# Graph one's LayerNorm ahead of the relu split on GpSimd, and a last projection in f32r

## The edit

Graph one's residual adds, statistics and LayerNorm move to earlier steps, and on GpSimd the LayerNorm stands before the split of graph two's first relu. GpSimd then also splits the relu of parts 0 and 1 of the last group into high and low f32r halves, and TensorE projects tiles 0 to 2 of that group by three f32r products where it had one fp32 product; tile 3 keeps the fp32 product. Some other pieces move by a step or more. The diff, cut:

```diff
@@ TensorE
             def project_out_last(t):
-                pe.wait_ge(s_t_relu, part_of(t) + 1)
-                pe.matmul(y_tile(t), relu_t[:, 1, cols(t)], w_in[:, 3, 1, :], start=False,
-                          stop=True).then_inc(s_t_y, 1)
+                if t == NT - 1:
+                    pe.wait_ge(s_t_relu, part_of(t) + 1)
+                    pe.matmul(y_tile(t), relu_t[:, 1, cols(t)], w_in[:, 3, 1, :], start=False,
+                              stop=True).then_inc(s_t_y, 1)
+                else:
+                    pe.wait_ge(s_t_rlo, part_of(t) + 1)
+                    for n, (rp, wp) in enumerate(((relu_hi, w_hi), (relu_hi, w_lo), (relu_lo, w_hi))):
+                        last = pe.matmul(y_tile(t), rp[:, 1, cols(t)], wp[:, 3, 1, :], start=False, stop=(n == 2))
+                    last.then_inc(s_t_y, 1)
...
# steps of TensorE, graph one: project_v(0,0,0,0) 2 -> 1, project_v(0,1,1,0) 5 -> 6,
#   project_v(0,1,1,1) 9 -> 8, project_qk(1,0,0) 11, 12 -> 10, 11, attend(0,0,(1..3)) 23 -> 24
# steps of TensorE, graph two: spread_rden(0,1) 3 -> 4, project_out_whole(2) 13 -> 14,
#   project_out_whole(3) 17 -> 16, spread_rden(1,0) 22 -> 20, attend(1,0,(0,)) 19 -> 17,
#   attend(1,0,(1..3)) 23 -> 22, spread_part(0) 24 -> 23, spread_part(1) 28 -> 27,
#   attend_part(1) 30 -> 28, project_out_tile(0) 28 -> 29
# steps of ScalarE, graph one: high_qk(0,1) 0 -> 1, high_qk(1,1) 3 -> 2, copy_v(0,0,0) 11 -> 10,
#   take_qk(1,0) 19 -> 17, take_qk(1,1) and copy_rden(0,0) 25 -> 26
# steps of ScalarE, graph two: copy_v(1,1,0) 7 -> 2, copy_rden(0,1) 7 -> 6,
#   copy_part_rden(0) 28 -> 26, copy_part_rden(1) 31 -> 28
# steps of VectorE, graph one: low_qk(0,1) 3 -> 2, low_qk(1,1) 5 -> 7, invert(0,0) 20 -> 21,
#   relu(0,0) 26 -> 27
@@ VectorE, graph two
-                        if s == 2:
+                        if s == 1:
                             invert(0, 1)
...
-                        if s == 20:
+                        if s == 17:
                             add_residual(0)
-                        if s == 26:
+                        if s == 19:
                             add_residual(1)
-                        if s == 26:
+                        if s == 23:
                             node_stats(0)
                             node_stats(1)
-                        if s == 26:
+                        if s == 23:
                             node_stats(2)
-                        if s == 26:
+                        if s == 24:
                             node_stats(3)
-                        if s == 27:
+                        if s == 26:
                             relu(1, 0)
-                        if s == 28:
+                        if s == 24:
                             node_mean_var()
@@ GpSimd
+            def split_part(p):
+                pool.wait_ge(s_t_relu, p + 1)
+                pool.tensor_copy(relu_hi[:, 1, nodes(p)], relu_t[:, 1, nodes(p)]).then_inc(s_t_rhi, 1)
+                pool.wait_ge(s_t_rhi, p + 1)
+                pool.tensor_tensor(relu_lo[:, 1, nodes(p)], relu_t[:, 1, nodes(p)],
+                                   relu_hi[:, 1, nodes(p)].bitcast(F32), ALU.subtract).then_inc(s_t_rlo, 1)
...
             widen(1, 0)
-            pool.wait_ge(s_y, 2)
-            split_relu(2)
             pool.wait_ge(s_aggr, NT)
             start_met(pool.tensor_scalar(var_eps[0][:], mean_var[0][:, :, 1], EPS, None, ALU.add)).then_inc(s_ve, 1)
             pool.wait_ge(s_ve, 1)
             pool.tensor_tensor(rstd[0][:], var_eps[0][:], minus_half[:], ALU.pow).then_inc(s_rstd, 1)
             pool.wait_ge(s_rstd, 1)
             for t in range(NT):
                 start_met(pool.tensor_scalar(out_sb[:, t, :], z[:, t, :], mean_var[0][:, t, 0:1],
                                              rstd[0][:, t:t + 1], ALU.subtract, ALU.mult)).then_inc(s_norm, 1)
+            pool.wait_ge(s_y, 2)
+            split_relu(2)
+            split_part(0)
+            split_part(1)
```

More of the change, by code:

```diff
@@ L172, in build @@
         s_t_relu = sem("s_t_relu")
+        s_t_rhi = sem("s_t_rhi")
+        s_t_rlo = sem("s_t_rlo")
         s_t_y = sem("s_t_y")
@@ L527, in _ @@
                             project_v(0, 0, 0, 1)
-                        if s == 5:
+                        if s == 6:
                             pe.wait_ge(s_qklo, 4)
                             project_v(0, 1, 1, 0)
-                        if s == 9:
+                        if s == 8:
                             project_v(0, 1, 1, 1)
-                        if s == 11:
+                        if s == 10:
                             pe.wait_ge(s_vc, 1)
@@ L540, in _ @@
                             project_qk(1, 0, 0, work_ps[:, 0, :], (0,))
-                        if s == 12:
+                        if s == 11:
                             project_qk(1, 0, 0, work_ps[:, 0, :], (1,))
@@ L570, in _ @@
                             attend(0, 0, (0,))
-                        if s == 23:
+                        if s == 24:
                             attend(0, 0, (1,))
-                        if s == 23:
+                        if s == 24:
                             attend(0, 0, (2,))
-                        if s == 23:
+                        if s == 24:
                             attend(0, 0, (3,))
@@ L590, in _ @@
                     else:
-                        if s == 3:
+                        if s == 4:
                             pe.wait_ge(s_vc, 3)
@@ L616, in _ @@
                             project_out_whole(1)
-                        if s == 13:
+                        if s == 14:
                             pe.wait_ge(s_rden, 2)
                             project_out_whole(2)
-                        if s == 17:
+                        if s == 16:
                             project_out_whole(3)
-                        if s == 22:
+                        if s == 20:
                             pe.wait_ge(s_z, 1)
                             spread_rden(1, 0)
-                        if s == 19:
+                        if s == 17:
                             copied(1, GS)
@@ L632, in _ @@
                             attend(1, 0, (0,))
-                        if s == 23:
[L634 to L640, removed]
+                        if s == 22:
+                            attend(1, 0, (1,))
+                        if s == 22:
+                            attend(1, 0, (2,))
+                        if s == 22:
+                            attend(1, 0, (3,))
+                        if s == 23:
                             pe.wait_ge(s_z, 2)
@@ L646, in _ @@
                             attend_part(0, (2, 3))
+                        if s == 27:
+                            spread_part(1)
                         if s == 28:
-                            spread_part(1)
-                        if s == 30:
                             attend_part(1)
-                        if s == 28:
+                        if s == 29:
                             project_out_tile(0)
@@ L742, in _ @@
                     if first:
-                        if s == 0:
+                        if s == 1:
                             high_qk(0, 1, work_ps[:, 0, :])
-                        if s == 3:
+                        if s == 2:
                             high_qk(1, 1, work_ps[:, 1, :])
-                        if s == 11:
+                        if s == 10:
                             copy_v(0, 0, 0)
@@ L756, in _ @@
                             take_qk(0, 1, work_ps[:, 0, :])
-                        if s == 25:
+                        if s == 26:
                             take_qk(1, 1, work_ps[:, 1, :])
-                        if s == 25:
+                        if s == 26:
                             copy_rden(0, 0)
@@ L763, in _ @@
                     else:
-                        if s == 7:
+                        if s == 2:
                             copy_v(1, 1, 0)
-                        if s == 7:
+                        if s == 6:
                             copy_rden(0, 1)
@@ L769, in _ @@
                             copy_rden(1, 0)
+                        if s == 26:
+                            copy_part_rden(0)
                         if s == 28:
-                            copy_part_rden(0)
-                        if s == 31:
                             copy_part_rden(1)
@@ L966, in _ @@
                             first_mask(s + 1)
-                        if s == 3:
+                        if s == 2:
                             low_qk(0, 1, work_ps[:, 0, :])
-                        if s == 5:
+                        if s == 7:
                             low_qk(1, 1, work_ps[:, 1, :])
-                        if s == 20:
+                        if s == 21:
                             invert(0, 0)
-                        if s == 26:
+                        if s == 27:
                             relu(0, 0)
                     else:
```

(18 more changed lines are left out.)

## The program it belongs to

```python
# per graph: 512 nodes, 256 features, 8 heads of 32; everything fp32
q, k, v = heads(x @ Wq), heads(x @ Wk), heads(x @ Wv)
scores = einsum('bhnd,bhmd->bhnm', q, k) / sqrt(32)
scores = where(adj, scores, -inf)
attn = softmax(scores, axis=-1)
out = einsum('bhnm,bhmd->bhnd', attn, v)          # heads back to (n, d)
y = relu(out) @ Wo
result = layernorm(x + y)                          # no scale, no shift, eps 1e-5
```

## Baseline

| | before |
|---|---|
| median of the runs | 104.35 us (104.17 to 106.14) |
| the profiled execution | 104.58 us, spans of its cores 99.8 to 102.4 us |
| TensorE busy, 75 to 82 us and 82 to 90 us | 6.99 of 7.00 and 8.00 of 8.00 us |
| VectorE busy, the same stretches | 6.98 and 7.79 us |
| GpSimd busy, the same stretches | 0.61 and 3.01 us |
| TensorE busy, 97.2 us to the end | 1.09 of 5.20 us |

### One profiled run, no edit

One profiled execution on the slowest core, in us unless ns is written; L12 is line 12 of the kernel. 1 busy time (PEld: TensorE's weight loads), 2 busy tenths in 40 slices (PEclk: granted clock), 3 DMA queues, 4 the chain that ended last, 5 costly groups with the idle time before them and its releaser, 6 DMA issues.

```text
span 101.7 us, 2153 instructions; the slowest of 8 cores (99.8 to 102.4 us)
## 1 busy us (share of the span) xinstructions
PE 93.0 (91%) x691; PEld 67.4 (66%) x691; DVE 81.8 (80%) x222; ACT 76.3 (75%) x187; POOL 38.8 (38%) x47
## 2 busy tenths in 40 slices
PE   5999783999999999999999999989999999999940
PEld 2354452899788858845999582789975828598810
DVE  2336999799997689935999793999999999986791
ACT  5300378599999999992999899699998975869510
POOL 3000224409930627479999400510002000999100
PEclk9999999999999999999999999999999999999999
DMA  2769689999996940888058840000000006000443
GB/s 23 213 147 295 218 203 218 222 147 326 239 216 202 291 147 6 201 209 208 2 117 209 206 93 1 0 3 0 0 6 0 0 3 203 12 0 0 147 158 108
DMA packets 9322, 12.71 MB, mean 125 GB/s; under 512 B 1120, under 2 KB 4704, under 8 KB 9312
## 3 DMA queue, kind: packets, MB, share of 16 engines
q1 hardware_dynamic: 9168, 12.46, 47.7%
q10 hardware_dynamic: 144, 0.13, 0.4%
HBM read 5.24 MB, written 1.05 MB: 62 GB/s over the span
## 4 chain that ended last, share of the span: by engine, by line
PE 62%; DVE 18%; DMA 11%; SPq 3%; issue 2%; ACT 1%; DVEq 0%
PE tr_ps L336 21%; PE sc_ps L311 12%; PE av_ps L397 11%; DVE probs L799 9%; DMA w_in<-in_L_gnn_Wq 7%; PE work_ps L342 5%; DMA stacks<-qk_parts 5%; DVE probs_t L820 4%; PE work_ps L367 4%; PE av_ps L424 3%; SPq L263 1%; PE work_ps L390 1%; DVE adj_in L919 1%; PE sc_ps L424 1%; SPq L242 1%
## 5 line engine op out<-in xcount | busy, mean ns | idle before, releaser
L675 ACT ACTIVATE probs<-probs,row_min 128x512 f32<-128x512 f32 x64 | 46.2, 724 | 3.9 <-DVE row_min L799 3.7
L799 DVE CUSTOM_DVE_ANT_0 probs<-sc_ps,mask 128x512 f32<-128x512 f32 x63 | 42.6, 686 | 4.5 <-PE sc_ps L311 3.2
L336 PE MATMUL tr_ps<-ident,probs 128*128 128x128 f32 x256 | 38.6, 273 | 1.1 <-DVE probs_t L820 0.6
L336 PEld LDWEIGHTS tr_ps<-ident,probs 128*128 128x128 f32 x256 | 31.1, 140 | 7.7 <-DVE probs_t L820 1.6
L311 PE MATMUL sc_ps<-stacks 96*128 96x512 f32 x60 | 27.3, 455 | 1.5 <-DMA stacks<-qk_parts 1.5
L685 ACT COPY probs_t<-tr_ps 128x512 f32<-128x512 f32 x33 | 19.0, 577 | 6.5 <-PE tr_ps L336 6.1
L820 DVE COPY probs_t<-tr_ps 128x512 f32<-128x512 f32 x31 | 21.3, 686 | 0.4 <-PE tr_ps L336 0.4
L311 PEld LDWEIGHTS sc_ps<-stacks 96*128 96x128 f32 x60 | 11.3, 189 | 7.5 <-DVE row_min L799 4.7
L675 ACT ACTIVATION_READ_ACCUMULATOR probs<-probs,row_min 128x1 f32 x64 | 12.2, 191 | 0.0
L397 PE MATMUL av_ps<-probs_t,v_sb 128*32 128x512 f32 x96 | 11.5, 598 | 0.0
L1055 POOL TENSOR_SCALAR mask<-adj_in 128x512 bf16<-128x512 int32 x4 | 7.7, 1930 | 0.3
(11 more groups left out here) (127 smaller groups left out, 138.2 us busy)
## 6 DMA issues: line engine op xcount, KB each, us to landing
stacks<-qk_parts SPq DMA_DIRECT2D x48, 128.0 KB, 2.5
xt_in<-in_x_t SPq DMA_DIRECT2D x4, 256.0 KB, 4.3
adj_in<-in_adj SPq DMA_DIRECT2D x4, 256.0 KB, 8.7
x_res<-in_x SPq DMA_DIRECT2D x2, 512.0 KB, 5.1
adj_in<-in_adj SPq DMA_DIRECT2D x1, 1024.0 KB, 8.7
out<-w_in SPq DMA_DIRECT2D x1, 512.0 KB, 3.4
out<-adj_in SPq DMA_DIRECT2D x3, 128.0 KB, 1.8
w_in<-in_L_gnn_Wq SPq DMA_DIRECT2D x2, 128.0 KB, 5.0
```

The lines of the kernel that those rows point to most:

```text
L336: last = pe.transpose(tr_ps[:, s % 2, cols(m)], probs[:, s % SLOTS, cols(m)], ident[:])
L675: act.activation(probs[:, s % SLOTS, :], probs[:, s % SLOTS, :], ACT.Exp, bias=row_min[:, s:s + 1], scale=-1.0, accum_out=den[:, g, HG * t ...
L799: start_met(dve.tensor_tensor_reduce(probs[:, s % SLOTS, :], scored(b, s), mask[:, t, :], 1.0, 3.0e38, ALU.add, ALU.min, row_min[:, s:s + ...
```

## Timing with the edit

Slower: a run takes 1.5% more time than it did.

The changed kernel took 106.08 us (median of 4 runs, 105.06 to 106.74); the kernel before beside it took 105.13 us (4 runs, 104.17 to 106.14). The ratio was 1.0148, interval 1.0087 to 1.0208. Medians are of all runs, but a ratio and its interval are of the fast runs alone, those within some 1.5% of the kernel's fastest (on that one chip 9 of the 12, with a median of 105.31 us, and 20 of the 35, with 105.12 us).

The account below looks back on a forecast made before the run. The prediction took TensorE's work and waits from 75 to 97 us as the bound; -0.24 us from f32r products and +0.4 us of waiting came to nothing that shows, so with slack in moved steps 104.2 us, range 103.0 to 105.6.

Parts of the forecast that it names:

- the level and the width: Whole kernel: forecast 104.2 us, range 103.0 to 105.6, with chance 0.86 of staying within 2%.
- its terms, -0.24 and +0.4: TensorE near the end: 0.24 us saved by f32r products, about 0.4 us waited beyond the base products at tile 0's projection.
- TensorE bounds the stretch from 75 us to the last attend: From about 75 us to 97.15 us the chain runs on TensorE almost without a gap; its work and waits count.
- The f32r products give back 3 x 0.08 = 0.24 us: Projections of three tiles: three f32r products take 0.35 us where one fp32 projection took 0.43 us, saving 0.24 us.
- The other moves come to nothing: Residual adds ahead of the attend block and attend parts moved forward keep their work; put at zero.
- GpSimd's order sets when the last projections can start: Normalisation before the third relu's split: splits end near 92 and 93 us, TensorE reaches tile 0 near 92.1, waits about 0.4.
- The slower way: VectorE full before the attend block: statistics at 85 us, GpSimd splits slip 1.5 us, giving 105.8 us; chance of slower 0.07.
- The faster way: Splits are in time and the moved attend closes TensorE's waits, giving about 103.2 us; chance of faster 0.07.

## Looking back

### Why the prediction was wrong: the work came out as forecast in its sum, the level and the range did not

**The main cause of the measured outcome is scatter ahead of the changed work.** Taken together the changes neither speed nor slow the work they touch: from graph one's step 8 to the end a core takes 78.20 us before and 78.15 us after, and from its first exponential, ahead of every moved piece, 87.82 and 87.94 us (medians of eight cores). The device time is that of the slowest core, and in the two first executions which core that is, and by how much, is mostly settled ahead of step 8. In the profiled execution of the changed kernel the first exponential began at 12.6 us on one core and at 15.5 us on another, in that of the kernel before at 12.5 and 14.9 us, and up to there the change touches nothing. With 12 runs of the changed kernel beside 35 of the kernel before on one chip the ratio was 1.002, interval 0.9975 to 1.0065. The first 1.0148 came from four runs of each at most, and its interval was narrower than the scatter: no stretch of work in the traces holds 1.5 us, and no second measurement showed them. Scatter is not quite all of it: on that one chip the time that lies outside the slowest core's span was 0.6 us longer with the change (last section), and the slowest span itself 0.3 us shorter (means of 103.0 and 103.4 us).

**The step that failed is the level and the width.** The prediction took 104.35 us, the median of three runs, as the level to add its sum to, and a range of 103.0 to 105.6 us. One more run, of 105.92 us, moved that median to 105.13 us. Of the 35 later runs of the unchanged kernel 16 lay above 105.6 us, and their median was 105.46 us; the quickest 20 of them alone have a median of 105.12 us. So a single run of the kernel before itself would have left the range nearly every second time. The spans of 99.8 to 102.4 us on the page of before already told that cores with the same work differ by 2.6 us, and the sum made nothing of it. Of the 1.88 us between 104.2 and 106.08 us, 1.11 us are the level (104.35 against 105.46 us), 0.35 us what the medians on one chip differ by, 0.27 us what four runs gave beyond twelve (106.08 against 105.81 us). The last 0.15 us are the forecast's own: its terms, -0.24 and +0.4, add up to 104.5 us, and it took 104.2 us for slack in the moved steps that it read from no row.

**TensorE bounds the stretch from 75 us to the last attend: right but for one place.** After the change the chain of waits runs on TensorE there, except from 78.30 to 79.55 us, where it goes through VectorE and GpSimd; TensorE itself stood about 0.4 us there and 0.36 us at 91.10 us.

**The f32r products give back 3 x 0.08 = 0.24 us: right.** With the fp32 products put back the stretch from the last exponential to the end grew from 10.36 to 10.57 us, so they are worth 0.21 us.

**The other moves come to nothing: right in the sum by luck, wrong in the parts.** The forecast put them at zero without working them out. Graph one's steps 0 to 8 became 0.29 us longer (9.60 to 9.89 us) and its steps 8 to 24 0.35 us shorter (18.17 to 17.82 us). Graph two from step 16 to the end became 0.33 us longer (29.94 to 30.27 us), in spite of the 0.21 us of the f32r products, so its moved steps cost about 0.54 us. TensorE's two breaks stand there: about 0.4 us for the widened sums and 0.36 us ahead of the attend of the second part. Neither can be had back singly. With the spread put back to step 22, TensorE waited for VectorE's copy instead and steps 16 to 24 of graph two stayed at 9.47 us. With the attend put back to step 30 the end came 0.90 us later.

**GpSimd's order sets when the last projections can start: right in time, wrong in where TensorE would stand.** The forecast had the statistics near 83.5, the normalisation's end near 90, the splits near 92 and 93 us; the trace has 83.24, 89.78, 91.71 and 92.86 us. But the 0.4 us of waiting did not arise at the split. TensorE was to reach the first tile's projection at 92.1 us; it reached it at 93.12 us, after the split, held up 0.36 us on the way by VectorE's copy of step 27 and by what had gone before. That this other wait is as long as the forecast one is luck. That the split was near is shown by the run with the attend of the second part put back: there the chain went through GpSimd, and TensorE stood 0.35 us for the split.

**The slower way, 105.8 us for late statistics, did not happen**, though its time is by chance close to the measured one: the statistics were on time. The faster way, 103.2 us, had nothing to close: TensorE was busy 14.99 of the 15.00 us from 75 to 90 us before the change.

What makes the start scatter is shown in part, in two places. The first is the projections ahead of the first exponential, where the slowest core of the changed kernel (102.9 us) lost its time. The chain of waits there:

```profile
1.63 5.45 DMA w_in<-in_L_gnn_Wk
...
8.81 0.43 PE work_ps L359
9.24 1.31 PE sc_ps L492 x3
10.55 1.28 PE work_ps L380 x4
```

TensorE stood 0.66 us for the weights of k, until 7.65 us. Then its granted clock was 0.88 from 7 to 8 us and 0.50 from 8 to 11 us, the lower of its two levels (1.2 and 2.4 GHz); on core 6 it was 1.00 in the same stretches, and a product of this shape took 0.23 us instead of 0.43 us. From there to the last product ahead of the scores core 1 took 4.64 us and core 6 2.75 us for the same work. The slowest core of the kernel before shows the same pace: 0.43 us for such a product up to 9.28 us, although the row of its clock gives 1.00. In the 35 later runs of that kernel the cores with a mean granted clock of 0.985 or less had spans of 103.6 us in the mean, those at 0.995 or more 101.5 us, and in 18 runs the slowest core was one of the former; where in the span they lost it is not recorded.

The second place is the first stacks (high and low parts of q and k, put together by DMA for the scores). In the kernel before, on core 7, the chain of waits has this row:

```profile
12.93 4.67 DMA stacks<-qk_parts
```

TensorE's fifth step waited there until 17.60 us for the first stacks to land. In the changed kernel core 5 stood 1.56 us at the same place:

```profile
18.20 0.47 PE L313 MATMUL sc_ps<-stacks 96*128 96x512 f32 x1 [1.56 <-DVE row_min L807]
```

The row minimum that is named ended by chance at that moment; it is not what this matmul waits for. By the landing events of the trace the last part of the first head's stacks landed at 18.07 us on core 5, 0.13 us ahead of the matmul, and on core 3, which stood 1.60 us, at 17.22 us, again 0.13 us ahead of it; on core 6 it had landed at 14.38 us. These two cores lost 1.4 us there against the others (4.3 us from the third to the fifth exponential, where the others took 2.5 to 2.9 us). The weights of v, in transfer at the same time, took 10.0 and 10.2 us from issue to landing on these two cores and 6.8 to 7.9 us on the six others. The Trainium skill, HBM Reference, section Specifications (TRN2), says that the two cores of a domain share its bandwidth; all runs here had all eight cores at work, so none shows what a core alone would see. Why a transfer is late on a given core in a given run stays open.

### What to carry to other kernels

On a program over several cores whose loads meet at the start, first set the forecast change beside the spread of the cores' spans: here 2.6 us between cores with the same work, against a change of a few tenths. Compare marks inside the trace from a point behind the loads (78.20 against 78.15 us) before a difference of 1% in the time is explained by an instruction. Begin such a stretch ahead of the first moved piece as well: what the early moves cost before the mark can come back behind it. And where an engine's queue was rearranged, judge moved pieces together: an early attend that shows a wait of 0.36 us of its own can be filling waits of 0.49 and 0.35 us for two other engines, and the end came 0.90 us later without it.

### What was not expected of the hardware

The device time exceeds the span of the slowest core by an amount that varies with the kernel, the chip and the run. On the chip of the 12 and 35 runs it was 1.87 to 3.13 us for the kernel before (mean 2.19 us), 2.61 to 3.01 us for the change (mean 2.80 us), 2.04 to 3.10 us with the earliest steps put back (12 runs), 2.78 to 3.03 us with the spread put back (10 runs), and 1.82 to 1.95 us for the change with the fp32 products and without the splits (10 runs). On another chip it was 1.89 to 3.33 us for the kernel before (mean 2.51 us, 13 runs). No row of the profile shows what passes there. Neither the splits nor the f32r products are shown to bring it: with both in place it was 2.04 us in one run and 1.82 us in another. On that one chip it put some 0.6 us on the change that no work inside the span explains, more than the 0.35 us by which the medians differed; the cause is open.
